# Edge layer: eight signals between engines on two alternating semaphores each, with constant waits

## The edit

`loop_laps` runs pass 0 ahead of a loop that holds two passes in each iteration, on TensorE and (in `body0` written out) on VectorE; ScalarE's loop had two passes already. Eight signals (`banked`, `batched`, `histed`, `products0`, `taken0`, `bank_out`, `copied0`, `turned0`) each get two semaphores, one for even and one for odd passes. Within a pass they count from zero, so that the waits compare with constants, a wait that reaches back over the start of a pass compares with the end count of the other semaphore, and the maker of a signal clears the semaphore of the next pass in the middle of the present one. The gates behind those waits are gone, others stand behind the register waits that stay, and all engines gate on one semaphore. Four one-time signals share semaphores with others to make room. The diff, without most of what these one-time signals add:

```diff
@@ -304,7 +304,29 @@
 
         def gate(e):
 
-            e.sem_inc(sem("gate_" + e.engine.name), 1)
+            e.sem_inc(sem("gate"), 1)
+
+        def loop_laps(e, body):
+
+            body(0, 0)
+            with e.Fori(1, ITERS // 2 + 1) as j:
+                body(j * 2 - 1, 1)
+                body(j * 2, 2)
+
+        def of_lap(name, lap):
+            return sem(f"{name}_{lap % 2}")
+
+        def lap_wait(e, name, lap, n, most):
+
+            if n > 0:
+                e.wait_ge(of_lap(name, lap), n)
+            elif lap:
+                e.wait_ge(of_lap(name, lap - 1), most + n)
+
+        def clear_next(e, r, lap, *names):
+
+            for name in names if r == R // 2 else ():
+                e.sem_clear(of_lap(name, lap + 1))
 
         def loop(e, body):
 
...
@@ -1254,8 +1276,8 @@
             chain(e.tensor_tensor_scan(out=stat["incl"][:, :], data0=ones[:, 0:TILES], data1=hist[:, :],
                                        initial=0.0, op0=ALU.mult, op1=ALU.add))
             chain(e.tensor_copy(col["tot"][:, :], stat["incl"][:, TILES - 1:TILES]))
-            e.sem_inc(sem("counted"), 1)
-            e.wait_ge(sem("offset"), 1)
+            e.sem_inc(sem("checked"), 1)
+            e.wait_ge(sem("bad_counted"), 2)
             chain(e.tensor_copy(col["offs"][:, :], pa[:, 0:1]))
             chain(e.tensor_copy(krow[:, :], pb[0:D, :]))
             chain(e.tensor_scalar(krowL[:, :], krow[:, :], 2.0, -1.0, ALU.mult, ALU.add))
...
@@ -1360,27 +1382,26 @@
 
             virtual_rows()
 
-            def hist_batch(b, h):
-                wait(e, "banked", b * CW - (4 if h == 0 else 0))
-                gate(e)
+            def hist_batch(b, r, lap, h):
+                lap_wait(e, "banked", lap, r * CW - (4 if h == 0 else 0), R * CW)
                 for oh, a, m in ((ohq, 0, P), (ohr, 1, TILES)):
                     last = row_onehots(e, oh[h], lane_keys[:, a, HIST[h].start:HIST[h].stop, :], m)
                     if a == 1:
-                        last.then_inc(sem("batched"), 1)
+                        last.then_inc(of_lap("batched", lap), 1)
                     yield
 
-            def count_batch(b, r, v):
+            def count_batch(b, r, lap, v):
                 if v == 0:
                     wait(e, "keys_copied", b + 1)
+                    gate(e)
                 if v < 2:
-                    wait(e, "histed", b * 2 + (v + 1))
+                    lap_wait(e, "histed", lap, r * 2 + (v + 1), R * 2)
                 else:
-                    wait(e, "banked", b * CW + (v - 1) * 4)
-                gate(e)
+                    lap_wait(e, "banked", lap, r * CW + (v - 1) * 4, R * CW)
                 for oh, a, m in ((ohq, 0, P), (ohr, 1, TILES)):
                     last = row_onehots(e, oh[v % 2], kb[:, r % 2, a, v * VS:(v + 1) * VS, :], m)
                     if a == 1:
-                        last.then_inc(sem("batched"), 1)
+                        last.then_inc(of_lap("batched", lap), 1)
                     yield
 
 
...
@@ -1431,8 +1452,9 @@
                 for _ in range(n):
                     next(steps, None)
 
-            def slot0(b, r, i, nb, nr, ni):
-
+            def slot0(b, r, i, lap, nb, nr, ni):
+
+                clear_next(e, r, lap, "batched", "taken0")
                 filling = iter(())
                 loop_chain(e.tensor_copy(lane_keys[:, :, :, :], qr[:, :, bass.ds(b * K, K)].unsqueeze(3)
                                          .broadcast_to([P, 2, K, 2])))
@@ -1440,51 +1462,52 @@
                     masks_of(nb, nr)
                     filling = fill_steps(nb, nr, ni)
                 for h in range(2):
-                    for _ in hist_batch(b, h):
+                    for _ in hist_batch(b, r, lap, h):
                         several(filling, 2)
-                for _ in count_batch(b, r, 0):
+                for _ in count_batch(b, r, lap, 0):
                     several(filling, 2)
                 for q, cols in enumerate(MAXQ):
-                    wait(e, "products0", b * NQ + (q + 1))
-                    gate(e)
+                    lap_wait(e, "products0", lap, r * NQ + (q + 1), R * NQ)
                     taking = scan_steps(max_chain, ring, b, r, masks[:, r, 1, :], ALU.min, ALU.max, cols, om[q % 2])
                     for v in range(2 * q + 1, min(2 * q + 3, VB)):
-                        for _ in count_batch(b, r, v):
+                        for _ in count_batch(b, r, lap, v):
                             several(taking, 1)
                             several(filling, 1)
                             several(taking, 1)
                     several(taking, len(cols))
                     e.wait_ge(sem(max_chain.name), max_chain.n)
-                    e.sem_inc(sem("taken0"), 1)
+                    e.sem_inc(of_lap("taken0", lap), 1)
                 settle(max_chain)
                 e.sem_inc(sem("scanned"), 1)
                 several(filling, K)
                 if nb is not None:
                     open_slot(nb, nr, ni)
 
-            def body0(i):
+            def body0(i, lap):
                 for r in range(R):
                     b = i * R + r
                     if isinstance(i, int) and i == ITERS - 1 and r == R - 1:
-                        slot0(b, r, i, None, None, None)
+                        slot0(b, r, i, lap, None, None, None)
                     else:
-                        slot0(b, r, i, b + 1, (r + 1) % R, i + (r + 1) // R)
+                        slot0(b, r, i, lap, b + 1, (r + 1) % R, i + (r + 1) // R)
             e.wait_ge(sem("tab0"), 16 * NGROUPS)
             masks_of(0, 0)
             several(fill_steps(0, 0, 0), K)
             open_slot(0, 0, 0)
-            body0(0)
-            with e.Fori(1, ITERS - 1) as i:
-                body0(i)
-            body0(ITERS - 1)
+            body0(0, 0)
+            with e.Fori(1, ITERS // 2) as j:
+                body0(j * 2 - 1, 1)
+                body0(j * 2, 2)
+            body0(ITERS - 2, ITERS - 2)
+            body0(ITERS - 1, ITERS - 1)
             chain(e.memset(zero_tile, 0.0))
-            e.sem_inc(sem("zero_tile"), 1)
+            e.sem_inc(sem("zero_row"), 1)
             e.wait_ge(sem("counts_out1"), 32 * (BLOCKS // 2))
             chain(e.memset(M, 0.0))
             e.sem_inc(sem("cleared"), 1)
             fix_vector(e, chain, 0, ALU.min, ALU.max, krowL, col["contL"])
-            e.wait_ge(sem("histed"), 2 * BLOCKS)
-            e.wait_ge(sem("banked"), CW * BLOCKS)
+            e.wait_ge(of_lap("histed", ITERS - 1), R * 2)
+            e.wait_ge(of_lap("banked", ITERS - 1), R * CW)
             chain(e.tensor_copy(stat["incl"][:, :], cnt))
             chain(e.tensor_scalar(stat["nsrc"][:, :], hist[:, :], 1.0, None, ALU.max))
...
@@ -1730,18 +1753,18 @@
             e.wait_ge(sem("degrees"), 1)
             e.activation(stat["ndst"][:, :], stat["deg"][:, :], ACT.Sqrt).then_inc(sem("rooted"), 1)
 
-            def counts_bank(b, u, v):
+            def counts_bank(r, lap, u, v):
 
                 for s in range(4):
-                    wait(e, "banked", b * CW + (v * 4 + s + 1))
-                    gate(e)
+                    lap_wait(e, "banked", lap, r * CW + (v * 4 + s + 1), R * CW)
                     k = v * VS + s * 4
                     e.activation(staged[u].rearrange("p (r k) -> p r k", k=P)[:, :, k:k + 4],
                                  bk[s % 2][:, 0:4 * TILES].rearrange("p (k r) -> p r k", k=4), ACT.Copy)\
-                        .then_inc(sem("bank_out"), 1)
-
-            def slot0(b, i, r, u, used):
-
+                        .then_inc(of_lap("bank_out", lap), 1)
+
+            def slot0(b, i, r, lap, u, used):
+
+                clear_next(e, r, lap, "bank_out", "copied0")
                 wait(e, "keys_turned", b + 1)
                 gate(e)
                 e.activation(kb[:, r % 2, :, :, :].rearrange("p a k h -> p (a k) h"),
@@ -1749,30 +1772,28 @@
                     .then_inc(sem("keys_copied"), 1)
                 for q, cols in enumerate(MAXQ):
                     rows, w = (P, len(cols) // 2 * P) if len(cols) > 1 else (D, P)
-                    wait(e, "turned0", b * NQ + (q + 1))
-                    wait(e, "products0", b * NQ + (q - 1))
-                    gate(e)
+                    lap_wait(e, "turned0", lap, r * NQ + (q + 1), R * NQ)
+                    lap_wait(e, "products0", lap, r * NQ + (q - 1), R * NQ)
                     e.activation(hT[0:rows, q % 2, 0:w], tp[q % 2][0:rows, 0:w], ACT.Relu)\
-                        .then_inc(sem("copied0"), 1)
+                        .then_inc(of_lap("copied0", lap), 1)
                     if q == 1:
                         wait(e, f"counts_out{u}", used)
                         gate(e)
                     for v in range(max(2 * q - 3, 0), 2 * q - 1):
-                        counts_bank(b, u, v)
+                        counts_bank(r, lap, u, v)
                 for v in range(2 * NQ - 3, VB):
```

(83 more changed lines are left out.)

## What the kernel has to compute

```python
edge_index = jnp.stack([src, dst])
h = jnp.maximum(_layernorm(x, axis=-1), 0.0)
x = x + _L0_gnn_ref(h, edge_index, ...)          # the edge layer
...
# _L0_gnn_ref:
x_i = x[dst]
x_j = x[src]
edge_features = jnp.concatenate([x_i, x_j - x_i], axis=-1)
h = jax.nn.relu(edge_features @ W1 + b1)
edge_messages = h @ W2 + b2
out = jax.ops.segment_max(edge_messages, dst, num_segments=x.shape[0])
return jnp.where(jnp.isfinite(out), out, jnp.zeros_like(out))
...
# the layers behind it sum the rows of the same edges
msg = (x * norm_src[:, None])[src]
agg = jax.ops.segment_sum(msg, dst, num_segments=n) * norm_dst[:, None]
```

## Where the time went without the edit

| what | value |
|---|---|
| median of three runs | 13722.42 us |
| profiled execution | 13741.14 us, span 13739.4 us |
| mean granted clock of TensorE | 0.706 of full speed |
| VectorE busy | 9055.3 us (66%) |
| GpSimd busy | 7645.8 us (56%) |
| TensorE busy | 7158.9 us (52%) |
| ScalarE busy | 5935.1 us (43%) |

### Profiler output for the unedited kernel

How to read it: one execution, slowest core, us unless ns; L and a number is a source line. 1 busy time by engine, 2 the same in 40 slices (tenths; PEclk the granted TensorE clock), 3 DMA queues, 4 the chain that set the end, 5 groups by cost and what they waited for, 6 DMA issues and landing times. The chain is left out here.

```text
span 13739.4 us, 235099 instructions
## 1 busy us (share of the span) xinstructions
PE 7158.9 (52%) x71916; PEld 5067.6 (37%) x71916; DVE 9055.3 (66%) x17849; ACT 5935.1 (43%) x10705; POOL 7645.8 (56%) x7069
## 2 busy tenths in 40 slices
PE   2266666666666664997999999600000000000066
PEld 1255555555555552554555555400000000000055
DVE  5398888888888995444444344466666666666585
ACT  0144444444444444776777677432222222222201
POOL 5677777777777763111111111377777777777700
PEclk9866666666666666998999899755555555555598
DMA  7333333333333334885788588422222222222297
GB/s 308 148 113 116 121 114 113 115 121 113 113 113 123 114 103 128 265 263 180 238 266 262 175 262 265 143 66 66 66 63 66 66 63 63 63 66 63 68 353 243
DMA packets 1287056, 1982.88 MB, mean 144 GB/s; under 512 B 257381, under 2 KB 1004742, under 8 KB 1281561
## 3 DMA queue, kind: packets, MB, share of 16 engines
q1 hardware_dynamic: 886377, 1080.50, 25.5%
q10 hardware_dynamic: 174288, 612.09, 11.7%
q0 software_dynamic: 225664, 281.41, 7.1%
HBM read 1171.31 MB, written 815.77 MB: 145 GB/s over the span
## 5 line engine op out<-in xcount | busy, mean ns | idle before, releaser
L636 POOL DMA_INDIRECT RF<-tab_edge_b,idx x3125 | 3501.2, 1120 | 1163.5 <-issue 922.6
L1181 POOL DMA_INDIRECT records<-RF,idx x3125 | 3139.9, 1005 | 984.8 <-issue 984.8
L1739 ACT ACTIVATE X<-bk 128x392 uint8<-128x392 f32 x4000 | 1775.7, 495 | 1591.2 <-PE bk L1898 1569.2
L685 DVE TENSOR_TENSOR HM<-iota_b,eqw 128x2048 bf16<-128x2048 bf16 x2000 | 2202.6, 1101 | 279.0 <-PE bk L1898 198.3
L1898 PE MATMUL kp<-HM,ident_b 128*128 128x98 bf16 x3125 | 275.1, 282 | 3820.4 <-DVEq L1648 3820.4
L1898 PE MATMUL bk<-HM 128*128 128x98 bf16 x16000 | 1518.0, 248 | 1369.6 <-DVE HM L685 771.4
L876 POOL DMA_INDIRECT agg<-RF,lastT x372 | 539.3, 1450 | 2854.5 <-ACT RF L808 2763.7
L769 PE MATMUL tp<-HM,RF 128*64 128x512 bf16 x12276 | 2001.4, 379 | 8.1 <-ACT HM L728 2.2
L1898 PEld LDWEIGHTS bk<-HM 128*128 128x128 bf16 x16000 | 1085.6, 116 | 1796.7 <-issue 1723.5
L1898 PEld LDWEIGHTS kp<-HM,ident_b 128*128 128x128 bf16 x3125 | 251.5, 142 | 3844.8 <-issue 3844.8
L775 PE MATMUL om<-HM,RF 128*64 128x512 bf16 x6138 | 1441.5, 379 | 0.0
(11 more groups left out here) (362 smaller groups left out, 15198.4 us busy)
## 6 DMA issues: line engine op xcount, KB each, us to landing
dst_f<-counts SPq DMA_DIRECT2D x465, 512.0 KB, 4.5
RF<-first_rows SPq DMA_DIRECT2D x250, 800.0 KB
counts<-X ACTq DMA_DIRECT2D x250, 784.0 KB
records<-RF ACTq DMA_DIRECT2D x88, 1960.0 KB, 8.2
RF<-records SPq DMA_DIRECT2D x220, 784.0 KB
crow<-counts SPq DMA_DIRECT2D x279, 512.0 KB, 4.6
first_rows<-RF ACTq DMA_DIRECT2D x25, 4000.0 KB, 53.2
edge_rows<-RF ACTq DMA_DIRECT2D x125, 800.0 KB
```

What stands on the lines that cost most here:

```text
L636: e.indirect_dma_start(out=ring[:, r, j, :], out_offset=None, in_=table[:, :], in_offset=bass.IndirectOffsetOnAxis(ap=idx[:, r, j:j + 1], ...
L685: return e.tensor_tensor(to[:, 0:n, :].rearrange("p k (q h) -> p k q h", h=2), iota_b[:, 0:m].rearrange("p (q h) -> p q h", h=2).unsqueeze ...
L1181: e.indirect_dma_start(out=records[:, :], out_offset=bass.IndirectOffsetOnAxis(ap=idx2[:, r, j:j + 1], axis=0), in_=msgs[MSG_OF[r]][:, j, ...
L1739: e.activation(staged[u].rearrange("p (r k) -> p r k", k=P)[:, :, k:k + 4], bk[s % 2][:, 0:4 * TILES].rearrange("p (k r) -> p r k", k=4), ...
```

## Expected

VectorE was taken to bound the edge layer, GpSimd close behind: VectorE's terms (160, 25, 45 us) sum to 230 us, about 100 us lost as GpSimd becomes the limit, so 130 us gained: 13592 us, range 13515 to 13665.

## Timing with the edit

The kernel now needs 0.96% more time.

The changed kernel took 13865.44 us (median of six runs, 13857.08 to 13886.37) against 13737.28 us for the kernel before in the same comparison: a ratio of 1.0096 with a 95% interval of 1.0083 to 1.0109, 0.96% slower. The profiled execution took 13856.96 us.

A forecast was written before the change was run, and what follows sets the result against it.

The forecast's parts named there:

- GpSimd, close behind VectorE, becomes the limit at 125 slots of 35.7 us, 4460 us: Edge layer: gathers of 1.12 us plus 0.30 us issue make GpSimd the limit, losing about 100 of VectorE's 230 us.
- VectorE alone gains 230 us: Edge layer, VectorE's path: 160 us of waits for TensorE, 25 us ahead of first one-hot, 45 us of loop returns.
- The waits recorded against TensorE's counts: VectorE in the edge layer: of 198.3 and 43.2 us of waits, two thirds go, 160 us.
- The gap ahead of a slot's first one-hot: VectorE in the edge layer: half of this 48.9 us gap goes, 25 us.
- the loop returns: VectorE's loop in the edge layer: 12 of 22 returns at 3.7 us go, 45 us.
- Two thirds of VectorE's waits for TensorE go because the hand-overs between TensorE and ScalarE lose register work: Edge layer: VectorE's waits of 198.3 and 43.2 us shrink by 160 us as each hand-over loses register work.
- The strongest way to a slower kernel: stalls of code loading in the doubled bodies, 13777 us: TensorE and VectorE loops: 3.7 us stalls, twice in each of 25 passes, about 13777 us; any slower outcome had chance 0.04.
- The layers behind do not change: Layers after the edge layer: the change leaves them as they were.

## Review

### Why the prediction was wrong

It forecast 13592 us (13515 to 13665) and a kernel 130 us faster; the change made it 128 us slower (13865.44 us against 13737.28 us).

**The main cause.** In each slot of the loop three one-hot instructions of VectorE, the first of quarters two to four, start 0.3 us earlier, because the register arithmetic and gates of their waits are gone. With that they come ahead of the start of a gather of GpSimd instead of together with it, and each of these gathers is held until the one-hot has ended: 1.73 us instead of 0.94 us. Summed over the loop, what gathers took beyond 0.94 us at these three one-hots grew from 21 to 280 us, now 2.28 us in a slot. At the 1.8 us addition at the end of a slot, during whose run GpSimd used to wait for indices and now starts gathers, it grew from 16 to 99 us. These 342 us are nearly all of the 348 us by which the gathers grew (3501.2 to 3848.9 us). GpSimd became the limit, and VectorE waits 330 us for it. Shown by one more instruction: with three gates put ahead of these one-hots the changed kernel took 13972.94 us, with four 13622.46 us (loop 4788.3 and 4480.5 us), as the fourth moved the one-hot from 0.10 us ahead of the gather's start to about 0.01 us ahead of it and the held gathers fell from 1.95 to 0.94 us. With four gates the changed kernel is inside the range that was forecast.

Point by point:

- *GpSimd, close behind VectorE, becomes the limit at 125 slots of 35.7 us, 4460 us.* That it becomes the limit, and that VectorE then waits for gathered rows, was right: its waits for indices fell from 211.7 to 12.5 us, and VectorE's wait for rows is 330.1 us. The step that failed is the 4460 us. The prediction took the 1.12 us of a gather as fixed. It is an average over gathers of 0.94 us and held ones, and which are held depends on where VectorE's one-hots start. With 1.232 us and 0.30 us of issue a slot costs GpSimd 38.4 us, more than VectorE's 36.7 us of before. (The 4460 us were wrong for a second reason that did not matter: three slots and more are gathered ahead of the loop, which leaves at most 122, 4355 us at 35.7 us.) Of the 348 us about 200 us came out of GpSimd's waits for indices, while its issue time grew by 29 us (900.1 to 929.3 us). So its last gather started 177 us later (5263.8 us, before 5086.5 us), and its lead over VectorE's last slot fell from 67 to 5 us: the loop grew by the 115 us that are left.

- *VectorE alone gains 230 us.* Right in size, as an estimate from the lists of waits: without its wait for gathers the loop takes VectorE 4704.6 - 330.1 = 4374.5 us, 215 us less than before. The kernel with four gates agrees, as its loop of 4480.5 us less some 117 us for the gates is about 4363 us. The waits recorded against TensorE's counts fell from 241.5 to 40.6 us, but 49.9 us of waits at the same places stand in the changed kernel in the row of VectorE's own scan (`HM L707 <- DVE RF L1416`), so 151 us are gained where 160 us were forecast. The gap ahead of a slot's first one-hot fell from 48.9 to 24.3 us (25 forecast), the loop returns from 82.3 to 60.8 us (45 forecast; there are 10 instead of 22, but each takes 6.1 us instead of 3.7, while in the kernel with four gates 10 returns took 39.3 us).

- *Two thirds of VectorE's waits for TensorE go because the hand-overs between TensorE and ScalarE lose register work.* The gain came, for another reason. In the kernel before the larger row of these waits has 198.3 us in 374 waits, 0.53 us each, at three places in each of 125 slots. The records of VectorE's queue at one of them (start in us from the span's start, ns, instruction) show its own instructions between the last scan step and the one-hot, about 0.1 us each:

```
3022.863   275 SCALAR_TENSOR_TENSOR   last scan step
3023.177    21 EVENT_SEMAPHORE        wait for the scan, signal taken0
3023.279    40 ALU_OP                 register for products0
3023.366    21 EVENT_SEMAPHORE        wait and gate
3023.462    40 ALU_OP                 register for banked
3023.549    21 EVENT_SEMAPHORE        wait and gate
3023.657  1290 TENSOR_TENSOR          the one-hot
```

  In the changed kernel with four gates ahead of these one-hots the same row read 202.0 us in 375 waits. The list names the last semaphore that the instruction had waited for; the time was VectorE's own. Had the prediction seen that, it would have known that these three one-hots would move by 0.3 us. (Three others of a slot moved too, by about 0.2 us, but the gathers at them did not get slower: beyond 0.94 us each they took 174 us before and 146 us in the changed kernel, summed over the loop.)

- *The strongest way to a slower kernel: stalls of code loading in the doubled bodies, 13777 us.* Wrong mechanism. The kernel before with nothing but the doubled loops took 13664.34 us, a ratio of 0.9951 (0.9934 to 0.9967). The changed kernel with the three signals that VectorE waits for in a slot and TensorE makes (`banked`, `histed`, `products0`) counted as before took 13694.83 us. So the loss is in the constant waits for those three signals.

- *The layers behind do not change.* For the change itself that held: from VectorE's last slot to the end both took 8586 us.

- That it is the place of VectorE's instructions and not their number was shown by the changed kernel with nine gates at the start of a slot: 13842.78 us, the gathers still at 1226 ns, where nine gates in the three places brought 13972.94 us and twelve 13622.46 us.

On sharing between the two engines, the Trainium skill, page "SBUF — State Buffer", section "Who interferes with whom", says that a VectorE instruction with two inputs in SBUF contends with a GpSimd instruction that reads SBUF. The same page of the Trainium skill, section "SBUF: two separate sides", says that the one that starts first has the shared ports for the whole instruction and that the other fully blocks. The traces here agree for GpSimd: the one-hot reads two SBUF operands, the gather takes its indices from SBUF, and a gather at 0.31 us into a 1.23 us one-hot takes 1.73 us. They differ for VectorE, and the measurement decides: a one-hot that starts up to 0.04 us ahead of a gather grows from 1.225 to about 1.27 us, and one that starts 0.09 us behind a gather's start still takes 1.225 us, so it is not blocked for the gather's 0.94 us. Which part of the gather it is that is held no run here tells.

### What to carry to other kernels

Before the duration of an instruction of a nearly limiting engine is used as its floor, look at its distribution beside the neighbour that it shares something with: here 0.94 us free and up to 2.00 us held, both hidden in the mean of 1.12 us. Where two engines run in a repeating pattern, a gain of 0.3 us on one can put it onto the wrong side of the other's start, so compare the starts of both in the timeline, and if they lie close, try a few cheap instructions of delay. A wait that occurs exactly at the places where an engine has several waits and register operations in a row, each with about the same length, is that engine's own sequencer until a run shows otherwise.

### What the runs showed of the hardware

- The edge is sharp. Over the traces of all eight kernels, the 1290 gathers that started up to 40 ns behind the recorded start of a one-hot took 0.94 to 0.96 us. Of nine that started 42 to 49 ns behind it, the four up to 45 ns were free and the five from 46 ns on were held. All 15,255 that started 50 ns or more behind it, and more than 130 ns ahead of its end, ended 810 to 838 ns behind its end, whatever their start; the longest held by a one-hot took 2.00 us. Of 3220 gathers that started in a one-hot's last 130 ns, all but four took 0.94 to 0.96 us.
- A one-hot that starts behind the gather's start, even by a few ns, does not hold it: in the kernel with four gates eleven gathers that started up to 20 ns ahead of a one-hot took 940 to 945 ns, and with five gates 352 of them, 61 to 100 ns ahead, took 940 to 956 ns.
- At the edge VectorE loses little: its 1.225 us one-hot took 1.25 to 1.30 us when a gather started up to 45 ns into it and was free.
- The fp32 addition of 128x1600 elements on VectorE, 1.8 us, holds gathers in the same way: in the changed kernel 124 gathers started in it, took 1.75 us on average and all but one ended 812 to 827 ns behind its end.
- A semaphore increment of its own on VectorE delayed what follows it by 92 to 93 ns (gap 444, 537 and 629 ns with three, four and five gates), though its record is 21 ns long.
